# The first weight parts and the first turned tiles in another order on ScalarE and GpSimd

**Profiler page.** The page is one execution under the profiler, slowest core; times in us unless marked ns, Lnnn a source line. Parts: engine busy times, 40 slices in busy tenths (PEclk is TensorE's granted clock), DMA queues, the critical chain, the costliest instruction groups (busy, mean ns, idle before and its releaser), DMA issues.

```text
span 1091.5 us, 29734 instructions
## 1 busy us (share of the span) xinstructions
PE 1044.1 (96%) x9833; PEld 504.9 (46%) x9833; DVE 847.6 (78%) x1331; ACT 660.4 (61%) x1334; POOL 531.5 (49%) x540
## 2 busy tenths in 40 slices
PE   5998899999999999899999999999999999989998
PEld 3534333333333333345544456666666666634443
DVE  5976999999999997398878927676767676758283
ACT  3323688888888889735620317777777777712020
POOL 6631143334333433435871947777777888610000
PEclk9998999999999999999999999999999999989999
DMA  9164121122112210044200077878887698458261
GB/s 259 27 169 106 36 56 46 46 70 61 44 44 72 59 44 25 5 151 155 78 1 1 2 272 246 268 269 276 313 284 237 228 319 294 170 197 264 66 226 39
DMA packets 72409, 150.66 MB, mean 138 GB/s; under 512 B 19460, under 2 KB 20868, under 8 KB 72356
## 3 DMA queue, kind: packets, MB, share of 16 engines
q1 hardware_dynamic: 52404, 109.51, 31.4%
q0 software_dynamic: 18304, 38.86, 10.7%
q10 hardware_dynamic: 1648, 1.58, 0.4%
HBM read 223.90 MB, written 38.80 MB: 241 GB/s over the span
## 4 chain that ended last, share of the span: by engine, by line
PE 71%; DVE 16%; issue 7%; ACT 3%; DMA 1%; POOL 1%; DVEq 0%; SPq 0%; ACTq 0%; POOLq 0%
PE PS L1483 17%; PE PS L1360 14%; PE PS L1465 8%; DVE maxes L1558 6%; PE PS L1502 6%; PE PS L1274 6%; PE PS L1223 4%; DVE max_low L1558 4%; PE PS L1155 4%; PE PS L1443 3%; PE PS L1252 3%; ACT att L1004 2%; PE PS L1327 2%; PE PS L1444 2%; DMA w_att<-in_L_attn_wq_dram 1%
## 5 line engine op out<-in xcount | busy, mean ns | idle before, releaser
L1004 ACT ACTIVATE att<-PS 128x512 f32<-128x512 f32 x576 | 312.5, 595 | 52.3 <-PE PS L1252 45.5
L1274 PE MATMUL PS<-att,v_head 128*32 128x256 f32 (+1 forms) x2560 | 178.8, 370 | 0.9 <-POOL att L793 0.9
L1558 DVE TENSOR_REDUCE maxes<-PS 128x2 f32<-128x1024 f32 (+2 forms) x192 | 172.7, 938 | 2.0 <-PE PS L1160 1.8
L1360 PE MATMUL PS<-XN,att 128*128 128x512 f16 x768 | 169.1, 382 | 0.3 <-ACT w_att L1066 0.3
L1558 DVE TENSOR_REDUCE max_low<-PS 128x2 f32<-128x1024 f32 x128 | 153.1, 1207 | 5.3 <-PE PS L1155 3.2
L919 POOL DMA_INDIRECT w_att<-xn_rows,idx x96 | 117.6, 1225 | 47.0 <-DVE w_att L1882 12.5
L793 POOL TENSOR_SCALAR_AFFINE_SELECT att<-att 128x512 f32<-128x512 f32 (+1 forms) x96 | 74.9, 787 | 127.9 <-ACT att L1004 127.1
L1252 PE MATMUL PS<-att 50*128 50x512 f16 (+1 forms) x640 | 112.2, 364 | 14.2 <-ACT att L1004 11.8
L1155 PE MATMUL PS<-att 48*128 48x512 f16 (+7 forms) x768 | 116.2, 327 | 8.8 <-DVE max_low L1558 3.8
L1360 PEld LDWEIGHTS PS<-XN,att 128*128 128x128 f16 x768 | 75.2, 98 | 92.1 <-issue 3.9
L1062 ACT ACTIVATE w_att<-PS 128x512 f32<-128x512 f32 x32 | 19.1, 598 | 159.6 <-PE PS L1360 159.6
(11 more groups left out here) (205 smaller groups left out, 1825.7 us busy)
## 6 DMA issues: line engine op xcount, KB each, us to landing
ring<-in_L_ffn_wg_dram SPq DMA_DIRECT2D x96, 512.0 KB
XT<-in_L_ffn_wg_dram SPq DMA_DIRECT2D x96, 512.0 KB
ring<-in_L_ffn_wd_dram SPq DMA_DIRECT2D x96, 256.0 KB
XT<-in_L_ffn_wd_dram SPq DMA_DIRECT2D x96, 256.0 KB
ring<-choice_y SPq DMA_DIRECT2D x16, 1024.0 KB, 7.2
att<-q_stacks SPq DMA_DIRECT2D x60, 128.0 KB, 2.5
xn_rows<-ring SPq DMA_DIRECT2D x16, 256.0 KB, 3.3
out_dram<-X SPq DMA_DIRECT2D x16, 256.0 KB, 6.8
```

Source lines behind the costliest of these rows:

```text
L1004: act.activation(probs[:, n0 % RING, u * BANK:(u + 1) * BANK], bank((2 * n0 + u) % EXP_BANKS), ACT.Exp, scale=HD ** -0.5 / QK_SCALE ** 2). ...
L1274: mm = pe.matmul(PS[32 * r:32 * r + 32, at:at + qn], v_head[b][:, kt, :], probs[:, (NS * b + s) % RING, a:a + qn], start=s in (0, NS0), st ...
L1360: mm = pe.matmul(bank(2 * (n % 2) + k), shared_w[:, 2 * k + w, C * s + c, at:at + P], v[:, c, tokens], start=(c == 0 and w == 0 and v is x ...
L1558: last = dve.reduce_max(out, src, AXX)
```

**Timings so far.**

| what | value |
|---|---|
| time, median of 3 runs | 1094.67 us (1093.06 to 1094.89) |
| profiled execution, its own time | 1093.33 us |
| its span in the trace | 1091.5 us |
| busy: TensorE, VectorE, ScalarE, GpSimd | 96%, 78%, 61%, 49% of the span |
| chain that ended last, by engine | PE 71%, DVE 16%, issue 7%, ACT 3%, DMA 1%, POOL 1% |
| first of 40 slices, busy tenths | PE 5, DVE 5, ACT 3, POOL 6, DMA 9 |

**Computes.**

```python
x = x + attn(layernorm(x), wq, wk, wv, wo)     # q = x@wq, k = x@wk, v = x@wv, causal softmax, @wo
h = layernorm(x)
logits = h @ router_w
topk = top_k(logits + router_bias, 4)          # scores: softmax of logits, scaled to sum 1 over the 4
routed = sum over 4 experts of score * ((silu(h@wg[e]) * (h@wu[e])) @ wd[e])
shared = sum over 2 experts of (silu(h@swg[s]) * (h@swu[s])) @ swd[s]
out = x + routed + shared
```

**Patch.** ScalarE copies the high parts of the first four turned tiles one after another; `part_high(1)` follows the fourth of them, then the square root of the next chunk's variance (`deviation(2)`), then `part_high(2)`. Before, `part_high(1)` stood behind the second tile and `part_high(2)` behind the fourth, ahead of `deviation(2)`. On GpSimd `part_low_w(1)` stands directly behind `part_scale(1)`; before, `part_scale(2)` stood between them.

```diff
             part_scale(0)
             part_low_w(0)
             part_scale(1)
-            for n in range(1, C + 2):
+            part_low_w(1)
+            part_scale(2)
+            for n in range(2, C + 2):
                 if n + 1 < C + 2:
                     part_scale(n + 1)
                 part_low_w(n)
...
                                    ACT.Copy, scale=X_SCALE).then_inc(xt_hi_ready, 1)
-                    if a in (1, 3):
-                        part_high((a + 1) // 2)
+                    if a == 3:
+                        part_high(1)
                     if a % 4 == 3 and a + 1 < NT:
                         deviation(a // 4 + 2)
+                    if a == 3:
+                        part_high(2)
```

**Predicted.** It took TensorE's first products to be bound by ScalarE's unrelated wait at `part_high(1)` for q's weights. Starting k's products at 13.75 instead of 16.34 us gave 2.6 us off, 2.5 kept: 1092.2 us, range 1090.8 to 1094.0 us.

**After the run.** New time over old: 0.9977, so close to no change.

| what | before | after |
|---|---|---|
| median of 22 runs each, us | 1092.89 (1090.05 to 1095.97) | 1090.16 (1088.45 to 1093.94) |
| profiled execution, its own time, us | 1093.33 | 1091.78 |
| its span, us | 1091.5 | 1089.9 |

The ratio is 0.9977 with a 95% interval of 0.9968 to 0.9986: 2.73 us less by the medians, 1.5 to 3.5 us by the interval. The kernel before was run again beside the changed one; its median of three runs, 1094.67 us, became one of 22 runs, 1092.89 us.

A forecast was written before the change was run, and what follows sets the result against it.

The forecast's parts named there:

- The products start 2.6 us earlier, at 13.75 us: At the start on TensorE: with the copies in front, k's products start at about 13.75 us, 2.6 us earlier than 16.34.
- The terms that were named, 12.5, 0.5 and 0.65 us: Before k's products: the fourth copy starts at about 12.5 us, takes 0.5 us, then VectorE's low part takes 0.65 us.
- The later high part of q's first weight quarter costs nothing, and the new order on GpSimd does little: q's first quarter: its low part is ready by 15.7 us, some 3 us before k's products end; GpSimd's order does little.
- The statistics of the next four tiles can follow as early, and the chain behind moves along: On VectorE: X's next chunk lands near 13 us, statistics follow as early; no load seen holding products, copies and statistics again.
- how soon they turn could add or take some tenths: TensorE's first 24 products, 7.28 us of slow and fast ones: the moment they turn fast shifts the gain by some tenths.
- The strongest way to no gain: Slow first stretch stays put, a later VectorE or GpSimd wait takes the rest: 1094.5 us; within 0.2% has chance 0.41.
- The sum, 2.5 us off: Whole kernel: the sum is 2.6 us off, of which 2.5 us is kept.
- The level: 1092.2 us, with a range of 1090.8 to 1094.0 us: Whole kernel's absolute time, forecast at 1092.2 us, range 1090.8 to 1094.0 us; faster by over 0.2% has chance 0.54.

**Why the prediction missed its range.**

The main cause of the 2.73 us is ScalarE's order. Its first high part of q's weights waits for a load and a scaling until about 13.9 us; before, the copies of the third and fourth turned tile stood behind it in ScalarE's queue although they need nothing of it. In front of it, they let k's products start at 13.89 in place of 16.34 us. With ScalarE's new order alone the kernel took 1089.89 us against 1092.44 before; with GpSimd's alone 1093.21 us, no gain.

- *The products start 2.6 us earlier, at 13.75 us.* 2.45 us, at 13.89. The copy and the low part took 0.61 and 0.70 us, which had been put at 0.5 and 0.65: those were shares of pairs that follow each other closely, and one alone takes longer. The terms that were named, 12.5, 0.5 and 0.65 us, add up to 13.65, not 13.75; the gaps between the steps, 0.09 us in the changed kernel's chain, account for the rest.
- *The later high part of q's first weight quarter costs nothing, and the new order on GpSimd does little.* Right: GpSimd began the low part that q's first products need at 14.62 us in the changed kernel and at 15.00 us without its new order, and took 1.2 us for it, while k's products, which run ahead of q's, ended only near 19.1 us in the changed one.
- *The statistics of the next four tiles can follow as early, and the chain behind moves along.* Right at its start: the statistics begin at 13.75 us with no wait for a load. What moved along was 1.89 us at v's first products.
- *TensorE's first products are slow and the later ones fast; how soon they turn could add or take some tenths.* The slow products come 0.43 us apart and the fast products about 0.2. Over the first 24 products, k's and q's first, this took 0.56 us of the gain in the profiled execution (7.84 us in place of 7.28) and added 0.09 us with ScalarE's order alone (7.19 us).
- *The strongest way to no gain: the slow stretch does not move with the start, and a later wait takes up the rest.* The first half came true in part: the turn to fast products moved by 1.19 us where the start moved by 2.45. No later wait took up the rest.
- *The sum, 2.5 us off.* By medians of 22 runs each 2.73 us, with an interval of 1.5 to 3.5 us that holds it. That the two lie so close is in part luck: only 0.1 us had been kept back for the slow products, which took 0.56 in the profiled execution, and the profiled pair shows 1.89 us at v's products, 2.2 us at the end of attention and 1.6 us in the span.
- *The level: 1092.2 us, with a range of 1090.8 to 1094.0 us.* This is the step that failed. The 2.5 us were taken off 1094.67 us, the middle of three runs. Over 22 runs the same kernel has a median of 1092.89 us and a spread from 1090.05 to 1095.97; 2.5 us off that is 1090.4 us, and 1090.16 was measured. The three runs happened to lie 1.8 us too high, and the range was laid around the wrong middle: its lower end left 1.4 us for an error in the base as well as in the change.

How much two executions differ where nothing was changed is seen in the traces. The last products of attention, first in the kernel before, then in the changed one and with ScalarE's order alone (the last number of each line is the start of the last product, in us):

```profile
L1274 PE MATMUL PS<-att,v_head x2560: 269/379/635, 107.0 to 458.7; 128*32 128x256 f32 x159, 128*32 128x128 f32 x38
```

```profile
L1278 PE MATMUL PS<-att,v_head x2560: 269/379/634, 106.0 to 456.5; 128*32 128x256 f32 x159, 128*32 128x128 f32 x38
```

```profile
L1276 PE MATMUL PS<-att,v_head x2560: 269/379/635, 104.3 to 456.0; 128*32 128x256 f32 x159, 128*32 128x128 f32 x38
```

With ScalarE's order alone the last product of attention started 2.7 us earlier than in the kernel before, but the span ended 5.2 us earlier (1086.3 against 1091.5): 2.5 us of this lie behind attention, where both kernels are the same. With GpSimd's order alone, which brought no gain, it started at 457.5 us, 1.2 us earlier than before. So a single pair of traces doesn't measure this change to better than a microsecond or two.

**What to carry to other kernels.**

An engine's queue is a line: before an instruction that waits for a late load, look at what stands behind it and needs nothing of it, and put that in front. Undoing the change on each engine by itself tells at once which half did the work. And where a change is worth two parts in a thousand, a forecast of the absolute time is as good as the base it starts from: three runs within 1.8 us of each other had a median that lay 1.8 us above that of 22.

**What the runs showed of the hardware.**

TensorE turned from slow to fast at different distances from the start of the same products, the 24 for k and q's first quarter. Each takes 512 columns: 512 columns in 0.43 us are 1.2 per ns, the lower of the two clock levels (1.2 GHz), and 512 in 0.21 us (14 weight loads in 2.96 us) are 2.4, the higher. From the start of the products to that step it took 3.82 us in the kernel before (idle for 3.9 us ahead of them), and behind 1.42 us of idle time 5.08 us in the changed kernel, 3.77 us with ScalarE's order alone and 4.25 us with the next chunk's square root put back. With transposes put into most of the idle time ahead, the 24 products ran at the higher level from the first and took 5.36 us. The granted clock in the table by stretch (PE busy in the third column; the last three are granted clock, DMA share and GB/s) reads 1.00 on both sides of the step in the changed kernel, so the level has to be read from the spacing:

```profile
16.00:18.00 2.00, 2.00 (x6) 0.76 (x5) 1.57 (x7) 0.93 (x2) 2.00 (x2) 1.00 1.05 385
...
20.00:22.00 2.00, 2.00 (x13) 1.17 (x12) 1.60 (x3) 0.53 (x2) 2.00 (x2) 1.00 1.07 216
```

The Trainium skill, "TensorE: Matmul & The Clock Gate", section "What's actually happening", says that the number of slow products at the start differs between runs of the same kernel. The traces fit that: 13, 10 and 11 slow products, in this order, in the three kernels just named with 1.42 us of idle time, whose TensorE had done the same work ahead. They differ in the order on the other engines, and each has one trace.

VectorE's four normalisations of tiles 4 to 7 got longer as they moved: 3.79 us in the changed kernel, where GpSimd scales and subtracts beside them from 15.74 to 21.60 us with hardly a gap, and 2.19 us in the kernel before, where GpSimd rests from 20.66 to 22.26 us. First the line of the changed kernel, then that of the one before:

```profile
17.21 3.79 DVE L1552 TENSOR_SCALAR XN<-X,mv,rstd 128x512 f32<-128x512 f32 x4
```

```profile
19.66 2.19 DVE L1548 TENSOR_SCALAR XN<-X,mv,rstd 128x512 f32<-128x512 f32 x4
```

Within the trace of the kernel before, the last two of the four ran while GpSimd rested and took 0.53 us each. Later in the same trace one normalisation, from 35.14 us, lay beside a single scaling by GpSimd; it took 5.58 us, the largest in the first line below (durations in ns), and ended 0.28 us behind the scaling in the second line:

```profile
L1548 DVE TENSOR_SCALAR XN<-X,mv,rstd x12: 528/546/5576, 6.8 to 35.1; 128x512 f32<-128x512 f32 x12
```

```profile
34.91 5.53 POOL L705 TENSOR_SCALAR w_att<-w_att 128x2048 f32<-128x2048 f32 x1
```

The Trainium skill, "SBUF — State Buffer", section "SBUF: two separate sides", says that VectorE, in a mode that uses two ports or with two inputs in SBUF, and GpSimd share a pair of ports which one of them holds for a whole instruction while the other waits. The pair of lines fits that. The first of the four in the changed kernel fits it less well: it took 0.88 us and ended at 18.08 us, in the middle of a scaling by GpSimd (17.19 to 18.68 us). No run here shows which mode the normalisations ran in, so that the ports are the cause is not shown. The 1.6 us are not on the chain that ended last in the changed kernel: the four were done at 21.00 us, ahead of the end of TensorE's 24 products (21.73 us).
